# All transposes on TensorE in a kernel of layer norm, gated feed-forward and causal attention

**Trace summary.** One profiled execution on the slowest core, in us unless ns is written; L12 is line 12 of the kernel. 1 busy time (PEld: TensorE's weight loads), 2 busy tenths in 40 slices (PEclk: granted clock), 3 DMA queues, 4 the chain that ended last, 5 costly groups with the idle time before them and its releaser, 6 DMA issues.

```text
span 1207.7 us, 16647 instructions; the slowest of 8 cores (1178.7 to 1207.7 us)
## 1 busy us (share of the span) xinstructions
PE 1125.0 (93%) x5202; PEld 512.6 (42%) x5264; DVE 477.7 (40%) x728; ACT 209.2 (17%) x364; POOL 92.6 (8%) x159
## 2 busy tenths in 40 slices
PE   4799999999999999999993399999999999999997
PEld 2344444444444444444441144444444444444443
DVE  5553444444432123222111034444444444445554
ACT  3331111111111110111010011111121211121110
POOL 2221111111110001111000000000000000000000
PEclk9899999999999999999997699999999999999999
DMA  8679983339332936733239968347346556668992
GB/s 283 197 206 191 197 236 96 105 111 229 62 70 45 164 53 172 194 99 103 88 101 78 103 126 207 91 97 157 79 93 135 135 101 151 133 123 197 234 218 88
DMA packets 197013, 167.60 MB, mean 139 GB/s; under 512 B 159168, under 2 KB 159168, under 8 KB 194624
## 3 DMA queue, kind: packets, MB, share of 16 engines
q1 hardware_dynamic: 176480, 101.51, 36.8%
q10 hardware_dynamic: 16704, 41.95, 13.0%
q0 software_dynamic: 3744, 23.07, 12.8%
HBM read 117.74 MB, written 33.55 MB: 125 GB/s over the span
## 4 chain that ended last, share of the span: by engine, by line
PE 90%; DMA 4%; another core or an unknown queue 2%; DVE 1%; issue 1%; ACT 1%; ACTq 0%; POOL 0%; SPq 0%; DVEq 0%; POOLq 0%
PE ps L944 20%; PE ps L884 14%; PE ps L837 13%; PE ps L844 13%; PE ps L927 12%; PE pst L927 7%; PE ps L870 5%; PE ps L971 4%; PE ps L855 2%; DMA wgi<-wgu 2%; DMA pT<-pb 1%; PE pst L971 1%; DMA xst<-xq 0%; PE pst L818 0%
## 5 line engine op out<-in xcount | busy, mean ns | idle before, releaser
L944 PE MATMUL ps<-xbuf,pT 128*128 128x512 bf16 x1056 | 243.4, 382 | 44.5 <-DMA pT<-pb 41.0
L837 PE MATMUL ps<-xnq,wgu_b 128*128 128x512 bf16 x768 | 184.3, 383 | 1.4 <-ACT xnq L707 1.4
L844 PE MATMUL ps<-xnq,wgu_b 128*128 128x512 bf16 x768 | 182.7, 381 | 0.0
L944 PEld LDWEIGHTS ps<-xbuf,pT 128*128 128x128 bf16 x1088 | 106.5, 98 | 174.9 <-issue 50.3
L884 PE MATMUL ps<-wd_b,hact 128*128 128x512 bf16 x752 | 164.9, 379 | 2.2 <-DVE hact L564 1.4
L927 PE MATMUL ps<-kbuf,qt 128*128 128x512 bf16 x680 | 155.0, 380 | 0.0
L564 DVE TENSOR_TENSOR hact<-silu,ps 128x512 bf16<-128x512 bf16 x96 | 66.0, 688 | 210.3 <-PE ps L844 201.6
L837 PEld LDWEIGHTS ps<-xnq,wgu_b 128*128 128x128 bf16 x768 | 75.6, 99 | 93.3 <-issue 5.2
L844 PEld LDWEIGHTS ps<-xnq,wgu_b 128*128 128x128 bf16 x768 | 75.5, 98 | 91.9 <-issue 2.2
L884 PEld LDWEIGHTS ps<-wd_b,hact 128*128 128x128 bf16 x768 | 75.1, 98 | 92.1 <-issue 1.7
L721 ACT ACTIVATE silu<-ps 128x512 bf16<-128x512 f32 x96 | 57.3, 597 | 261.6 <-PE ps L837 261.6
(11 more groups left out here) (54 smaller groups left out, 554.2 us busy)
## 6 DMA issues: line engine op xcount, KB each, us to landing
xst<-xo SPq DMA_DIRECT2D x48, 512.0 KB, 5.5
xbuf<-xn_s ACTq DMA_DIRECT2D x64, 256.0 KB, 4.5
xn_s<-xnr SPq DMA_DIRECT2D x48, 256.0 KB, 5.3
wgu_b<-wgu POOLq DMA_DIRECT2D x20, 512.0 KB, 8.0
xst<-xq SPq DMA_DIRECT2D x16, 512.0 KB, 15.1
xres<-xq ACTq DMA_DIRECT2D x16, 512.0 KB, 5.1
out<-oacc ACTq DMA_DIRECT2D x16, 512.0 KB, 3.2
wd_b<-wd POOLq DMA_DIRECT2D x3, 2048.0 KB, 32.1
```

The costliest lines, as they stand in the source:

```text
L837: ins = t.matmul(ps[:, lo:lo + 512], wgu[:, hb % WG, 0, c, :], xnq[:, 4 * qb:4 * qb + 4, c, :], start=(c == 0), stop=(c == DC - 1))
L844: ins = t.matmul(ps[:, lo + 512:lo + 1024], wgu[:, hb % WG, 1, c, :], xnq[:, 4 * qb:4 * qb + 4, c, :], start=(c == 0), stop=(c == DC - 1))
L944: ins = t.matmul(ps[:, 2048 + hf * 512:2048 + (hf + 1) * 512], pT[n % NPT][:, 4 * i + jj, :], xbuf[slot][:, jj, hf * 512:(hf + 1) * 512], ...
```

**Old kernel.**

| what | value |
|---|---|
| time, median of 3 runs | 1208.8 us (1205.9 to 1340.81) |
| profiled execution: its own time | 1209.19 us |
| profiled execution: span of the slowest core (core 0) | 1207.7 us |
| spans of the other cores | 1178.7 to 1190.7 us |
| TensorE busy on core 0 | 1125.0 us (93%), 5202 matmuls on record |
| VectorE / ScalarE / GpSimd busy | 477.7 / 209.2 / 92.6 us |
| share of TensorE in the chain that ended last | 90% (DMA 4%) |
| DMA traffic | 167.60 MB in 197,013 packets, 159,168 of them under 512 B |

**Computes.**

```python
x  = X                                    # (2, 8192, 1024) float32
xn = layernorm(x)
q, k, v = xn @ Wq, xn @ Wk, xn @ Wv       # 1024 x 1024 each
w  = softmax(causal(q @ k.T) / 32)
s  = w @ v
wg, wu, wd = int weights * (1 / 127)      # hidden size 3072
g  = silu((silu(xn @ wg.T) * (xn @ wu.T)) @ wd.T)
out = x + s * g
```

**Change tried.** All row tiles, all softmax weights and all results are transposed by TensorE against an identity and copied from PSUM by ScalarE. The transposed keys are stored to DRAM (`kT_s`) and read back by plain DMAs. The two PSUM banks `pst` are kept for transposes, so that the scores have two places of a ring in place of three; the lag is two units in place of three. All loads of attention are issued by SyncE, in quarters, spread over the units; the queries of tiles 4 to 15 come one tile at a time and Wv in eight parts. The last units run in the order (6,12), (6,13), (6,15), (7,15), (6,14), (7,14), and the last tile is finished and stored in two halves. In the first stage the load of the fourth gate/up block moves forward and its cast moves back.

```diff
-UNITS = [(sb, t) for sb in range(8) for t in tiles_of(sb)]
+UNITS = [(sb, t) for sb in range(6) for t in tiles_of(sb)]
+UNITS += [(6, 12), (6, 13), (6, 15), (7, 15), (6, 14), (7, 14)]
...
-LAG = 3
+SPOT = {b: b % 4 if b < 12 else (4, 5, 0, 1)[b - 12] for b in range(NT)}
+LAG = 2
...
         if n < NU:
             order.append(("qk", n))
+        if 0 <= n - 1 < NU:
+            order.append(("pt", n - 1))
         if 0 <= n - LAG < NU:
             order.append(("av", n - LAG))
-        if n in TAKE and TAKE[n] >= 14:
+        if n in TAKE:
             order.append(("yt", TAKE[n]))
...
-SLOT = {w: k % 3 for k, w in enumerate(SCORE_RING)}
+SCORE_RING = [w for w in ATT if w[0] in ("qk", "vo")]
+TRANS_RING = [w for w in ATT if w[0] in ("pt", "yt")]
+SLOT = {w: k % 2 for ring in (SCORE_RING, TRANS_RING) for k, w in enumerate(ring)}
...
-    xnr = at("xnr", [128, 8, DM], BF16, WD + 32768)
+    xnr = at("xnr", [128, 4, DM], BF16, WD + 32768)
+    kst = at("kst", [128, 4, DC, 128], BF16, WD + 40960)
...
-                s.dma_start_transpose(out=kbuf[b % NKB][:, jj, :, :],
-                                      in_=xn_s[b, jj]).then_inc(s_kl[b % NKB], 16)
+                place_free(s, b)
+                columns_stored(s, b)
+                s.dma_start(out=kbuf[SPOT[b]][:, jj, :, :].rearrange("p c q -> p (c q)"),
+                            in_=kT_s[b][:, jj, :]).then_inc(s_kl[SPOT[b]], 16)
...
+            load_first_gate_up(3)
             for w in ORDER:
                 if w[0] == "x":
                     x = w[1]
-                    if x == 4:
-                        load_first_gate_up(3)
...
-                    s.dma_start_transpose(out=pT[k][:, 0:4 * nb, :],
-                                          in_=pb[:, n % NP, 0:512 * nb]).then_inc(s_pt[k], 16)
...
                     if x == 3:
                         cast(0, 1)
                         cast(1, 0)
                         cast(1, 1)
+                    if x == 7:
+                        cast(3, 0)
+                        cast(3, 1)
...
-                    if w[2] == 0 and w[1] < 2:
-                        cast(w[1] + 2, 0)
-                        cast(w[1] + 2, 1)
+                    if w == ("f", 0, 0):
+                        cast(2, 0)
+                        cast(2, 1)
...
+            def empty_weights(n):
+                nb = len(unit_blocks(n))
+                a.wait_ge(s_pt, n + 1)
+                if n >= 2:
+                    a.wait_ge(s_av, n - 1)
+                a.activation(out=pT[:, n % 2, 0:4 * nb, :].rearrange("p k q -> p (k q)"),
+                             in_=trans_of(("pt", n), 512 * nb), func=AF.Copy).then_inc(s_pe, 1)
...
                 if w[0] == "x":
-                    if w[1] < 16:
-                        transpose_tile(w[1])
+                    transpose_tile(w[1])
...
+            def transpose_weights(n):
+                ring_free(("pt", n))
+                nb = len(unit_blocks(n))
+                dst = trans_of(("pt", n), 512 * nb)
+                t.wait_ge(s_ex, n + 1)
+                for k in range(4 * nb):
+                    ins = t.transpose(dst[:, k * 128:(k + 1) * 128],
+                                      pb[:, n % 2, k * 128:(k + 1) * 128], ident[:])
+                ins.then_inc(s_pt, 1)
```

More of the change, by code:

```diff
@@ L107, in tiles_of @@
 def tiles_of(sb):
-    tiles = list(range(2 * sb, NT))
-    return tiles if sb < 7 else tiles[::-1]
-UNITS = [(sb, t) for sb in range(8) for t in tiles_of(sb)]
+    return list(range(2 * sb, NT))
+UNITS = [(sb, t) for sb in range(6) for t in tiles_of(sb)]
+UNITS += [(6, 12), (6, 13), (6, 15), (7, 15), (6, 14), (7, 14)]
 NU = len(UNITS)
 UNIT = {u: n for n, u in enumerate(UNITS)}
+FIRST_UNIT = {sb: min(UNIT[(sb, t)] for t in tiles_of(sb)) for sb in range(8)}
 LAST_UNIT = {sb: max(UNIT[(sb, t)] for t in tiles_of(sb)) for sb in range(8)}
-FIN = [t for sb in range(8) for t in tiles_of(sb) if t // 2 == sb]
+FIN = [t for sb, t in UNITS if t // 2 == sb]
 PLACE = {t: f for f, t in enumerate(FIN)}
-NKB = 4
-LAG = 3
-NP = 3
-NPT = 4
+SPOT = {b: b % 4 if b < 12 else (4, 5, 0, 1)[b - 12] for b in range(NT)}
+NTH = {b: sum(1 for c in range(b) if SPOT[c] == SPOT[b]) for b in range(NT)}
+LAG = 2
 def unit_blocks(n):
@@ L130, in units_of_tile @@
     return [UNIT[(sb, t)] for sb in range(t // 2 + 1)]
-TAKE = {UNIT[(t // 2, t)] + LAG + (4 if t < 2 else 1): t for t in range(NT)}
-PROJ = {n + (2 if t < 14 else 1): t for n, t in TAKE.items()}
-STEPS = NU + LAG + 3
+TAKE = {UNIT[(t // 2, t)] + LAG + (8 if t < 2 else 1): t for t in range(NT)}
+PROJ = {n + 1: t for n, t in TAKE.items()}
+STEPS = NU + LAG + 2
 def parts_by_unit():
+    window = {1: (5, 13), 6: (FIRST_UNIT[4] + 1, FIRST_UNIT[6] - 2),
+              7: (FIRST_UNIT[5], FIRST_UNIT[7] - 2 - LAG)}
+    for sb in range(2, 6):
+        window[sb] = (LAST_UNIT[sb - 2], FIRST_UNIT[sb] - 2)
     parts = {}
-    for sb in range(1, 8):
-        first = LAST_UNIT[sb - 2] if sb >= 2 else 4
-        room = (16 if sb == 1 else len(tiles_of(sb - 1))) - (6 if sb == 1 else 1)
+    for sb, (first, end) in window.items():
         for part in range(8):
-            n = first + part * room // 8
+            n = first + part * (end - first) // 8
             parts.setdefault(n, []).append((2 * sb + part // 4, part % 4))
@@ L237, in build @@
     kbuf = [at("kbuf%d" % k, [128, 4, DC, 128], BF16, off)
-            for k, off in enumerate((0, 8192, 32768, 40960))]
+            for k, off in enumerate((0, 8192, 32768, 40960, 98304, 106496))]
     xbuf = [at("xbuf%d" % k, [128, 4, DM], BF16, off)
-            for k, off in enumerate((16384, 49152, 57344, 65536))]
+            for k, off in enumerate((16384, 49152, 57344, 65536, 114688, 24576))]
     qt = [at("qt%d" % k, [128, 4, DC, 128], BF16, off)
@@ L244, in build @@
     wv = at("wv_b", [128, DC, DM], BF16, 155648)
-    pb = at("pb", [128, NP, DM], BF16, 172032)
-    pT = [at("pT%d" % k, [128, 8, 128], BF16, off)
-          for k, off in enumerate((178176, 180224, 182272, 210048))]
+    pb = at("pb", [128, 2, DM], BF16, 172032)
+    pT = at("pT", [128, 2, 8, 128], BF16, 176128)
     yb = at("yb", [128, 2, DM], BF16, R + 4096)
@@ L257, in build @@
     tr = pst.bitcast(BF16)
-    psb = ps.bitcast(BF16)
     def set_at(n):
@@ L303, in build @@
         s_xo = sem("s_xo")
-        s_xs = [sem("s_xs%d" % k) for k in range(8)]
-        s_xs2 = [sem("s_xt%d" % k) for k in range(4)]
+        s_xs = [sem("s_xs%d" % k) for k in range(4)]
+        s_xs2 = [sem("s_xt%d" % k) for k in range(2)]
+        s_ko = sem("s_ko")
+        s_ks = [sem("s_ks%d" % k) for k in range(4)]
+        s_ks2 = [sem("s_kt%d" % k) for k in range(2)]
         s_wi = [sem("s_wi%d" % k) for k in range(H0)]
@@ L317, in build @@
         s_gs = [sem("s_gs%d" % k) for k in range(2)]
-        s_kl = [sem("s_kl%d" % k) for k in range(NKB)]
-        s_vl = [sem("s_vl%d" % k) for k in range(NKB)]
-        s_ql = [sem("s_ql%d" % k) for k in range(4)]
+        s_kl = [sem("s_kl%d" % k) for k in range(6)]
+        s_vl = [sem("s_vl%d" % k) for k in range(6)]
+        s_q0 = sem("s_q0")
+        s_ql = {t: sem("s_ql%d" % t) for t in range(4, NT)}
         s_rl = [sem("s_rl%d" % k) for k in range(4)]
@@ L328, in build @@
         s_ex = sem("s_ex")
-        s_pt = [sem("s_pt%d" % k) for k in range(NPT)]
-        s_yp = sem("s_yp")
-        s_ye = sem("s_ye")
+        s_pt = sem("s_pt")
+        s_pe = sem("s_pe")
         s_av = sem("s_av")
@@ L334, in build @@
         s_l = sem("s_l")
-        s_yt = [sem("s_yt%d" % k) for k in range(2)]
+        s_yt = sem("s_yt")
+        s_ye = sem("s_ye")
         s_vo = sem("s_vo")
@@ L339, in build @@
         s_ad = sem("s_ad")
+        s_fl = sem("s_fl")
+        s_al2 = sem("s_al2")
+        s_ol = sem("s_ol")
         def sync_prog(s):
@@ L382, in load_first_gate_up, with load_queries, load_values, load_residual @@
                             in_=wgu_h[hb]).then_inc(s_wi[hb], 16)
+            def load_queries(t):
+                s.dma_start(out=qt[t // 4][:, t % 4, :, :].rearrange("p c q -> p (c q)"),
+                            in_=qT_s[t // 4][:, (t % 4) * DM:(t % 4 + 1) * DM]
+                            ).then_inc(s_ql[t], 16)
+            def load_values(b, jj):
+                place_free(s, b)
+                rows_stored(s, b)
+                s.dma_start(out=xbuf[SPOT[b]][:, jj, :],
+                            in_=xn_s[b, jj]).then_inc(s_vl[SPOT[b]], 16)
+            def load_residual(f):
+                t = FIN[f]
+                xr, gr = rest_of(f)
+                place = f - 12 if f >= 14 else f % 2
+                if 2 <= f < 14:
+                    s.wait_ge(s_ad, f - 1)
+                s.dma_start(out=xr, in_=xq_h[t]).then_inc(s_rl[place], 16)
+                s.dma_start(out=gr, in_=g_s[t]).then_inc(s_rl[place], 16)
+            def store_out(f):
+                t = FIN[f]
+                if f < NT - 1:
+                    s.wait_ge(s_ad, f + 1)
```

(142 more changed lines are left out.)

149 lines of the change are left out of this document (70 added, 79 removed).

**Forecast.** The prediction took TensorE to bound the kernel almost everywhere, busy 326.59 of 330 us in the long stretch of attention. It summed 1208.8 + 62 - 38 - 6 - 9 - 4 = 1213.8 us, with a range of 1193 to 1238 us.

**Effect.** The edit cost 1.7% of the run time.

The kernel after takes 1.0168 of the time before, with a 95% interval of 1.012 to 1.0215: four executions of 1228.2 to 1232.8 us against three of 1205.9 to 1213.5 us. (Two more of the kernel after, in which one die had a granted clock of about 0.82, took 1461 us and are left out of the ratio, as is one of 1340.8 us of the kernel before.) The profiled execution has a span of 1231.2 us on core 2, and the eight cores lie close together, 1220.1 to 1231.2 us, where those of before lay between 1178.7 and 1207.7 us.

What follows compares the result with a forecast made beforehand.

Steps and rivals of the forecast that it cites:

- no difference over 2%: Whole kernel: time within 2% of before, chance 0.72; faster by over 2% 0.08, slower by over 2% 0.20.
- Transposes, +62 us: Row tiles, softmax weights and results: 1,040 added TensorE transposes of 128 columns, at 60 ns each, add 62 us.
- The estimate of 60 ns between matmuls: TensorE's stream: each added transpose takes an estimated 60 ns; seven steps within one first-stage set were about 57 ns.
- The rival of 91 ns: TensorE's stream: transposes cost 91 ns as in the first stage, adding 94 us, about 1246 us; slower by over 2% had 0.20.
- The copies of the transposes: Attention: copies to SBUF, about 1 us each, fall on ScalarE, busy 61 of 330 us, and hide.
- The wait for transposed weights, -38 us: Around the two waits for transposed softmax weights, 41.0 us in all: 38 us of TensorE idle time come back.
- The clock, -6 us: Stretch around the two weight waits, mean granted clock 0.90: some 6 us back from a clock that no longer falls.
- The start, -9 us: Kernel start: swapping a load and a weight cast ends a ScalarE copy's 7.9 us lateness; about 9 us with other waits.
- The end, -4 us: Last 28 us, with 8.5 us without matmuls: halves and the mixed passes save about 4 us.

**Why the prediction was nearly right in time, and which of its terms were off.**

The forecast was 1213.8 us, with a range of 1193 to 1238 us, and no difference over 2% as the likeliest case; the measured 1228.2 to 1232.8 us lie in it. The ratio of 1.0168 is four times the forecast loss of 0.4%, and its interval reaches just past 2%; it rests on three executions of the kernel before, and on another chip the loss is estimated at 1.1%, from a run with more transposes. The mechanism was right, that TensorE is the bound engine and each transpose put on it costs its full step; what the sum lacked was a price for the buffer places that the change gave up.

The main cause of the measured outcome: the row tiles of the other cores, which serve as keys, were put on TensorE, which was the bound engine, and that bought nothing. It costs 384 transposes of 56 ns, 21.5 us, and a new wait in the feed-forward, 6.9 to 15.7 us by core, with slower matmuls behind it. With this part alone undone the kernel took 1200.1 us, 0.9855 (0.982 to 0.9891) of the time before, and no wait for keys came back; with only the new wait taken away it took 1220.6 us, 1.0033 (1.0008 to 1.0057). The 20.5 us between these two, measured on one chip, are the 384 transposes.

Point by point, the forecast terms against the two traces of the slowest cores:

- **Transposes, +62 us.** Right: 58.5 us. The estimate of 60 ns between matmuls came from seven steps inside one set of eight; the chain shows 56 ns, and with every transpose of weights doubled sixteen of them took 0.89 us. The rival of 91 ns, read from the busy time of the first stage, fell: busy time counts the ends, which the next matmul overlaps. The Trainium skill, "TensorE: Matmul & The Clock Gate", section "Wait — 56ns, not 53.3ns?", gives 55.6 ns from start to start for 128 columns at full clock, and this trace agrees with its 56 ns. The copies of the transposes hid behind TensorE's work, as forecast: no wait of TensorE for a copy of weights is on record in the kernel after, and one of 1.4 us for the copy of a result.
- **The wait for transposed weights, -38 us.** Right: idle time at the start of attention fell from 41.1 to 0.9 us. But the sum books it as what the transposes on TensorE buy, and that was too simple. With weights and keys both transposed by DMA and the rest of the kernel as after, the order of the loads above all, one wait of 5.58 us was left at that place; with it the waits came to 19.0 to 28.4 us by core, most of them elsewhere.
- **The clock, -6 us.** Right in kind; 4.0 us of it can be read. The mean granted clock rose from 0.74 to 1.00 at the start of attention. In the kernel before three groups of matmuls behind the two waits, of 8, 16 and 16, took 3.19, 4.27 and 5.17 us, where such groups take 1.73, 3.45 and 3.45 us at 2.4 GHz. When the other terms are summed, 6.3 us of the difference of the spans are left for it.
- **The start, -9 us.** Mis-sized: TensorE's idle time up to 84 us fell by 3.1 us (25.9 to 22.8). The wait for ScalarE's copies gave 5.9 us, and the cast that was moved back made a new one of 2.4 us.
- **The end, -4 us.** Mis-sized: the idle time of the last stretch fell from 8.45 to 6.85 us.
- **Missing: the places given up.** The sum had no term for it; the prediction weighed the engines' time and their waits, and says nothing of places. The normalized rows kept four places in place of eight, and between 84 and 121 us five stores of transposed tiles, of 256 KB each, were put into a stretch in which the DMA engines were already busy for the whole time. A store of rows that had taken 56.9 us to land before, with nobody waiting, took 63.4 us; now its place was needed. VectorE stood 23.07 us behind that store, TensorE 15.7 us behind VectorE, and the clock of that stretch fell to 0.89, so that the two groups of eight matmuls behind the wait took 3.57 and 2.32 us in place of 1.73 us: 0.89 is the mean of a stretch at 2.4 GHz and, right behind the standstill, at the lower level of 1.2 GHz (a granted clock of 0.50 over 3.64 us). With the own columns stored later and the rows normalized one place later TensorE's longest wait for VectorE there was 2.7 us, on one core.

With these the sum is 58.5 - 40.2 - 6.3 - 3.1 - 1.6 - 2.0 (other idle time of the feed-forward and attention) + 15.75 + 2.4 = 23.5 us, the difference of the spans; the 6.3 us are what closes it. The forecast change was 5.0 us, 18.5 us less. The missing term alone is 18.2 us of that. That the rest comes to nearly nothing is luck: the savings at the start and the end were put 8.3 us too high, and against that stand 3.5 us too much for the transposes and 4.5 us of savings that were not counted or put too low.

One thing the sum hid: the metric is the slowest core, and the wait that was removed was an uneven one. Core 0 waited 41.0 us for weights in the kernel before, cores 1, 3 and 6 only 8.4 to 11.2 us, and 4.2 to 8.0 us for the first keys, a wait that core 0 did not have and that went too. So those lost far more than the metric shows: core 3 went from 1178.7 to 1220.1 us.

The Trainium skill, "VectorE: DVE Perf Modes", section "Rules for kernel authors", advises TensorE for a 128 by 128 transpose where PSUM can take the result, and the DMA otherwise. For the keys of this kernel, whose TensorE is busy nearly all the time, the runs say the opposite, 0.9855 by DMA against 1.0033 on TensorE without its extra wait, and the measurement decides.

**What to carry to other kernels.**

On an engine that is busy nearly all the time, price moved work by its step in the chain of waits (0.45 us for eight transposes), not by busy time or by the duration of one instruction, and move only the part whose waits it really removes: undo each part alone before keeping all. Count the buffer places that a change gives up as a cost as well, above all where the DMA engines are busy all the time: look there for stores that land late and that nobody waits for yet. And look at all cores before pricing a wait that one of them shows: a gain on the slowest core ends at the next slowest.

**What the runs showed of the hardware.**

- A transpose of 128 by 128 in a stream of matmuls costs 56 ns, with its weight load of 98 ns wholly hidden, in sets of 4, 8 and 16.
- Issuing one DMA can hold SyncE for a long time in a stretch in which the DMA engines are busy throughout: 20.42 us for one load in the kernel after, where others took 0.4 us. A store of rows took up to 63.4 us to land there, with a median of 5.4 us.
- Which core of the kernel before is the slowest changes from one execution to the next: on one chip the cores lay between 1173.2 and 1211.9 us with core 2 the slowest in one execution, and between 1168.8 and 1204.1 us with core 7 the slowest in another. That it is always the wait for transposing DMAs is not shown, since only one execution has a trace.
